# First layer of a two-layer recurrent kernel: two score products ahead of the transpose of the row maxima, its negation on ScalarE, a signal of its own for the gating product

**Profile.** The page is one execution under the profiler, slowest core; times in us unless marked ns, Lnnn a source line. Parts: engine busy times, 40 slices in busy tenths (PEclk is TensorE's granted clock), DMA queues, the critical chain, the costliest instruction groups (busy, mean ns, idle before and its releaser), DMA issues.

```text
span 1062.5 us, 16258 instructions
## 1 busy us (share of the span) xinstructions
PE 980.8 (92%) x6122; PEld 548.3 (52%) x6122; DVE 568.7 (54%) x1377; ACT 757.9 (71%) x922; POOL 203.9 (19%) x144
## 2 busy tenths in 40 slices
PE   2699899999999989999989989999998998999995
PEld 1588743344378853334347875334436886333431
DVE  6845744554465663472654574456447357346352
ACT  5253589988853479997955357998894436999885
POOL 3200021322120020240230002043022001114123
PEclk9799999999999989999999998999999999999998
DMA  6000033000000013200000002300000000320000
GB/s 236 1 2 1 1 49 62 1 2 1 1 22 2 1 19 50 43 2 2 1 20 2 1 1 39 51 22 1 1 1 21 2 1 10 50 33 1 1 1 23
DMA packets 14428, 20.66 MB, mean 19 GB/s; under 512 B 2848, under 2 KB 11136, under 8 KB 14080
## 3 DMA queue, kind: packets, MB, share of 16 engines
q1 hardware_dynamic: 14336, 19.41, 8.5%
HBM read 7.85 MB, written 2.10 MB: 9 GB/s over the span
## 4 chain that ended last, share of the span: by engine, by line
PE 72%; DVE 9%; ACT 6%; issue 6%; SPq 4%; POOL 2%; DMA 1%; DVEq 0%; POOLq 0%; ACTq 0%
PE ps L1090 69%; SPq L351 4%; ACT big L1046 3%; PE ps L1489 1%; DVE st L275 1%; DVE mx L483 1%; POOL st L866 1%; DVE xn L451 1%; DVE wk L731 1%; DVE wk L541 1%; ACT xn L1018 1%; DVE flags L419 1%; DVE wk L476 1%; PE ps L1110 1%; DVE qk_max L556 0%
## 5 line engine op out<-in xcount | busy, mean ns | idle before, releaser
L1046 ACT ACTIVATE big<-ps 128x1024 f32<-128x1024 f32 x512 | 493.8, 1034 | 50.5 <-PE ps L1090 48.6
L1090 PE MATMUL ps<-big,vaug 128*32 128x512 f32 x2048 | 272.6, 604 | 3.7 <-DVE wk L731 2.5
L1090 PE MATMUL ps<-hid 32*128 32x512 f32 x1024 | 130.5, 493 | 3.5 <-ACT big L1046 1.9
L1090 PE MATMUL ps<-hid,fw_sb 128*128 128x512 f32 x416 | 100.6, 396 | 0.0
L866 POOL TENSOR_TENSOR st<-st 128x4 f32<-128x4 f32 x16 | 16.2, 1011 | 433.9 <-DVE st L530 325.8
L965 ACT ACTIVATE wk<-ps,cols_sb 128x512 f32<-128x512 f32 x64 | 40.5, 687 | 78.3 <-PE ps L1090 74.2
L1090 PEld LDWEIGHTS ps<-hid 32*128 32x128 f32 x1024 | 49.1, 181 | 77.1 <-issue 42.0
L1090 PEld LDWEIGHTS ps<-hid,fw_sb 128*128 128x128 f32 x416 | 77.8, 188 | 17.6
L879 POOL TENSOR_TENSOR qz<-qz,wk 128x512 f32<-128x512 f32 x32 | 41.2, 1287 | 232.6 <-DVE wk L701 232.6
L1090 PEld LDWEIGHTS ps<-big,vaug 128*32 128x32 f32 x2048 | 41.0, 108 | 69.7 <-issue 41.6
L719 DVE SCALAR_TENSOR_TENSOR big<-ps,sm,big 128x128 f32<-128x128 f32 x128 | 44.2, 346 | 46.6 <-PE ps L1090 35.9
(11 more groups left out here) (210 smaller groups left out, 1630.5 us busy)
## 6 DMA issues: line engine op xcount, KB each, us to landing
hid<-spl SPq DMA_DIRECT2D x288, 32.0 KB
xnext<-in_x SPq DMA_DIRECT2D x4, 512.0 KB, 3.9
out<-qz SPq DMA_DIRECT2D x8, 256.0 KB, 2.3
big<-in_fw SPq DMA_DIRECT2D x1, 1877.0 KB, 9.2
wk<-in_lw SPq DMA_DIRECT2D x1, 1476.0 KB, 14.3
big<-in_fw SPq DMA_DIRECT2D x1, 939.0 KB, 11.0
cst_sb<-in_cst SPq DMA_DIRECT2D x1, 440.0 KB, 4.5
xn<-in_aw SPq DMA_DIRECT2D x1, 320.0 KB, 5.2
```

What stands on the lines that cost most here:

```text
L1046: up(ms_exp, a.activation(prob[:, at:at + 2 * CH].rearrange("p (h n) -> p h n", n=CH), ps[:, bank:bank + 2, :], ACT.Exp, scale=HDM ** -0.5))
L1090: return t_.matmul(out_, lhsT, rhs, start=start, stop=stop, **kw)
```

**Starting point.**

| what | value |
|---|---|
| time, median of 3 runs (lowest, highest) | 1065.94 us (1064.5, 1068.49) |
| the profiled execution: its own time, its span | 1064.29 us, 1062.5 us |
| granted TensorE clock, mean of the span | 0.979 |
| busy: TensorE, ScalarE, VectorE, GpSimd | 92%, 71%, 54%, 19% |
| chain that ended last: TensorE, VectorE, ScalarE | 72%, 9%, 6% |
| second item: row blocks from, first network unit, first sum with the row of negated maxima | 291.81, 297.31, 305.98 us |
| second item, ScalarE: a Copy, the next Silu, the table load before the first Exp | 297.00, 298.04, 306.65 us |
| duration of that table load | 1.28 us |
| in 300 to 345 us TensorE's matmuls waited for | `mx` L483 1.3 us, an Exp L976 0.7 us, a rounding L465 0.6 us |

**Task.**

```python
xn = _layernorm(x)
# attention of layer 0
e = jnp.einsum('biq,bjq->bij', q, ak)
alpha = jax.nn.softmax(e, axis=-1)
out = jnp.einsum('bij,bjv->biv', alpha, u)
# gated network of layer 0, _tlin(x, w, s) = (x @ w.T) * s
h = jax.nn.silu(_tlin(x, w1_w, w1_s)) * _tlin(x, w2_w, w2_s)
h = jax.nn.gelu(_tlin(h, h1_w, h1_s), approximate=False)
h = jax.nn.gelu(_tlin(h, h2_w, h2_s), approximate=False)
g = _tlin(h, w3_w, w3_s)
x = x + s * _silu(g)
```

**Patch.** The first two score products are made as soon as the seventh maximum is taken, ahead of the wait for the eighth and of the transpose. ScalarE negates the transposed maxima after its second Silu, where VectorE did it behind the maxima. The gating product raises a new signal `gated`, which TensorE's units 2 and 3 (of both halves) wait for in place of `hid_hi`, the signal of the rounding.

```diff
-        chain = sig("chain", 172, 1, 14)
+        chain = sig("chain", 164, 1, 14)
...
+        gated = sig("gated", 8)
...
                     h_ = act32[n_ % 3]
-                    step(v.scalar_tensor_tensor(h_, ps[:, L1_BANKS[c][m % 2] + 1, :], col("w2s", m), h_, ALU.mult, ALU.mult))
-                    own()
+                    up(gated, v.scalar_tensor_tensor(h_, ps[:, L1_BANKS[c][m % 2] + 1, :], col("w2s", m), h_, ALU.mult, ALU.mult))
+                    v.wait_ge(gated.sem, gated.at(b, n_ + 1))
                     split_hidden(n_, 2 * c, m)
...
                 step(v.memset(uaug[:, :, D:D + 1], 1.0))
-                v.wait_ge(maxT.sem, maxT.at(b, 1))
-                up(neg_ok, v.tensor_scalar(negT[:, :], ps[0:NT, 6, 0:P], -1.0, None, ALU.mult))
...
                         up(l1_act, a.activation(act32[n_ % 3], ps[:, L1_BANKS[c][m % 2], :], ACT.Silu, scale=col("w1s", m)))
+                        if u == 1:
+                            a.wait_ge(maxT.sem, maxT.at(b, 1))
+                            up(neg_ok, a.activation(negT[:, :], ps[0:NT, 6, 0:P], ACT.Copy, scale=-1.0))
...
                     if m >= 2:
-                        t_.wait_ge(hid_hi.sem, hid_hi.at(b, KM * c + m - 1))
+                        t_.wait_ge(gated.sem, gated.at(b, KM * c + m - 1))
...
                     row_scores(7)
+                    t_.wait_ge(row_max.sem, row_max.at(b, NT - 1))
+                    score_products(0)
+                    score_products(1)
                     t_.wait_ge(row_max.sem, row_max.at(b, NT))
                     t_.transpose(ps[0:NT, 6, 0:P], mx[:, :], ident).then_inc(maxT.sem, 1)
-                    score_products(0)
-                    score_products(1)
                     l1_unit(0, 2, general)
                     l1_unit(0, 3, general)
```

**After the run.** The edit hardly moved the run time (-0.48%).

| | before | after |
|---|---|---|
| time, median (lowest to highest), 20 runs each | 1066.81 us (1062.34 to 1072.41) | 1060.99 us (1058.59 to 1069.1) |
| ratio of the times, 95% interval | | 0.9952 [0.9934, 0.9969] |
| profiled execution: own time, span, granted clock | 1064.29, 1062.5 us, 0.979 | 1063.32, 1061.5 us, 0.986 |
| first network matmul to first sum with the negated maxima, item 2 | 306.21 - 297.31 = 8.90 us | 306.72 - 298.90 = 7.82 us |

The stage is counted to the matmul that makes the sum; the 305.98 of the table of the kernel before is the start of its weight load. The two medians lie 5.8 us apart; the ratio, by which this text goes, makes it 5.1 us of 1066.8 at its centre, 3.3 to 7.0 us by its interval. The changed kernel was also timed later, in 12 further runs on another occasion, at 0.9983 [0.996, 1.0007].

A forecast was written before the change was run, and what follows sets the result against it. TensorE sets the pace around the change and waits for VectorE. 4 items times 0.95 us make 3.8 us, less 0.1 us an item for the row of negated maxima, 3.4 us in all: 1062.5 us, range 1059.0 to 1066.2.

The forecast's parts named there:

- What followed: Behind unit 3 in each item: scores, exponentials and the rest hang on that unit and move with its 0.95 us.
- The second half of the network: Between second-layer units: TensorE has no wait for VectorE there, so the new signal gives nothing.
- The idle 1.32 us ahead of the transpose: Second item, TensorE waiting for the eighth maximum: six matmuls move into this stretch, with no gain of their own given.
- Size of the gain in an item: First layer, unit 3: it enters near 304.2 in place of 305.18, 0.95 us earlier in each of 4 items.
- the start of the first gating product: VectorE, second item: without the negation it follows the memset, at about 301.57 in place of 302.09, 0.52 us.
- The rounding's term: TensorE's unit 2: the gating product's own signal lets it enter as that product ends, 0.43 us of rounding earlier.
- The row of negated maxima: Negation ends about 0.15 us later, its reader comes 0.8 to 0.95 us sooner; 0.1 us an item taken off.
- The table load on ScalarE: Negation on ScalarE draws 1.28 us loads; item ends 1.3 us later, 1071 us; strongest way to end slower (slower: 0.04).

**Why the prediction was right, and which terms were off.**

The forecast was 1062.5 us, 3.4 us less than before, and the kernel took 1060.99 us over 20 runs, 0.48% less (interval 0.31 to 0.66%). In 12 later runs it was 0.17% less, from 0.4% less to 0.07% more. In the first series the direction is clear of noise, in the later one it isn't; the centres of the two ratios are 5.1 and 1.8 us, with 4.3 us, the gain of the stages, between them. The mechanism held, with two terms off, which both made the forecast smaller. That 3.4 us, too small by the stages, lies midway between the 5.1 and 1.8 us of the times is luck.

**The main cause.** VectorE's chain from the last row maximum to the gating product of unit 1 decides when TensorE may make the last network unit of the first half, unit 3, and the first sum with the negated maxima follows right behind that unit. The change takes two things out of this chain: the negation of the transposed maxima, with its wait for the transpose, and the rounding for which TensorE waited although only the gating product frees its banks. The stage from the first network matmul to the first sum with the negated maxima fell from 8.90 us to between 7.80 and 7.83 us in every item, 4.3 us in four. With the signal alone it was 8.45 us, with the negation on ScalarE alone 8.27 us, and with both but the two score products left in their old place 7.82 us: 0.45 and 0.63 us are the whole 1.08.

What followed moved with it in the changed kernel, as the prediction had it: the first layer, from the first network matmul to the first product of the second layer's projections, took 4.34 us less over the four items, and 4.0 us less in a second profile. The second half of the network has no such wait: from the first attention matmul to that product every item took 52.4 us before and after, so the signal gave nothing there, as was forecast. With one part alone the first layer kept less than the stage gained: 0.9 of 1.8 us with the signal, 1.1 of 2.5 us with the negation, the rest going into TensorE's wait ahead of the first attention matmul. Whether that wait only scatters is open.

**The idle 1.32 us ahead of the transpose.** The prediction said that the six matmuls of the two score products go into it, and gave them no term of their own. That was right in the sum: put back behind the transpose, they left the stage at 7.82 us, since unit 2 then starts as late as the products end and unit 3 starts no later. The first layer was 3.6 and 4.2 us shorter than before in the two profiles without the move, against 4.3 and 4.0 us with it. In time the kernel without the move was at 0.9995 in one series of runs and 0.9964 in another, the changed kernel at 0.9952 and 0.9983; the two were timed side by side only for the second figures, where the order is the other way round. So no time is shown for the move, and one or two microseconds either way stay open. Moved alone, without the other two parts, the products made the kernel 6 us slower (1071.78 us), and the trace shows them no longer covering the wait for the rounding. TensorE then idled 1.49 and 0.66 us ahead of units 2 and 3, and its granted clock fell to the lower level in three items of four, where a matmul took 0.63 us instead of 0.39; the stage was 9.86 us there and 9.02 in the item that kept the clock. The first layers together took 4.4 us more; the rest of the 6 us was not traced. The direction of this fits the Trainium skill, "TensorE: Matmul & The Clock Gate", section "What's actually happening", by which throttled is the default and activity is what releases the clock.

**Size of the gain in an item.** The prediction had unit 3 start 0.95 us earlier, since without the negation the first gating product follows VectorE's memset (0.52 us) and since the rounding (0.43 us) is no longer waited for. Measured were 1.09 us for unit 3 (7.87 less 6.78 us from the first network matmul) and 1.08 for the stage. The term that was too small is the start of the first gating product: it followed the last maximum directly, level with the memset (303.04 and 303.06), so that it came 0.64 and not 0.52 us sooner (4.78 us after the first network matmul before, 4.14 after), and the kernel with the negation alone gained 0.63 us in the stage. The rounding's term, 0.43, measured 0.45.

**The row of negated maxima.** 0.1 us an item was taken off in case its transfer lands last; no row stood behind this size. It did not land last: the transfer was issued 5.03 us after the first network matmul, at 303.93 and 0.09 us later than before, and the sum that reads it stood at 306.72, right behind the network's matmuls and with no idle time of TensorE. This deduction and the small start term are why 3.4 us were forecast where the stage gave 4.3.

**The table load on ScalarE.** The prediction's way to end slower was a load of a function table, 1.28 us, around the negation on ScalarE. There is none: a Silu at 300.96, the Copy at 303.57 and the next Silu at 304.60 ran without a load, and the Silu waited for TensorE. The Trainium skill, "ScalarE: Activation LUTs", section "Table sets: the hidden batching unit", says that cheap functions such as Copy are in every set; this trace agrees.

**The range.** It was 7.2 us wide, and single runs of the changed program covered more, 1058.59 to 1069.1 us. Its profiled execution (1063.32 us) gave back 3.46 of 4.34 us in the second layer's head: beside a wait of 2.8 us the clock was low for some 10.2 us in its second item, for 6.8 us in that of the kernel before. One profile against one profile would have read this change as 0.97 us.

**What to carry to other kernels.**

Ask of each wait on the bounding engine which event truly frees the resource: here the gating product freed the banks, and the wait stood on the rounding behind it, 0.45 us an item. A wait of 1.3 us on the bounding engine can be worth nothing when the next wait on the same engine has the same source behind it. Shorten the source's chain first: work that is moved by itself into the first wait no longer covers the later one, which cost 6 us here. When runs of one program scatter by more than the change is worth, measure a stage between two marks in the trace: where the clock held it repeated here to 0.03 us, while medians turned their order round. Follow the gain beyond the stage as well, since a later wait can take up part of it.

**What the runs showed of the hardware that had not been expected.**

- With TensorE idle for 1.49 and then 0.66 us, ending 1.85 us apart, the clock fell to its lower level in three items of four. With 1.32 and 0.64 us in the kernel before, and 1.32 us alone in the one without the move, no item lost its clock in this stage.
- Around the branch into the rest of the network TensorE can stand still with nothing that the profile shows to wait for: 0.47 us ahead of its first attention matmul in one execution, 2.77 us behind its second in another, where the clock fell too. Why is open.
- How long the clock stays low after the same 2.8 us wait differs: between two profiles of the changed program the second item's stretch from the first product of the second layer's projections to the first of its attention took 29.4 and 26.9 us.
